# Recurrent layers of a two-block decoder: the output projection accumulates, centred, onto the centred residual in one PSUM bank

## The chip, the cores and the metric

The kernel runs on one core of one Trainium2 chip. The metric is device time in microseconds of one launch, which computes all 4096 tokens. A core has five engines with a queue each, and each runs its queue in order: TensorE (matmul, PE in the profile), VectorE (DVE), ScalarE (ACT), GpSimd (POOL) and SyncE (SP, which only issues DMAs here). They wait for each other through semaphores.

## The reference, cut to what matters

The model is a decoder of two blocks (recurrent layers, cross-attention, a slot-routed feed-forward; then a state-space layer, cross-attention, a mixture of experts). The change touches the first part, four recurrent layers over x of 64 sequences x 64 steps x 128 channels:

```
for l in range(n_layer):                                  # 4 layers
    h = layer_norm(x, ln1_w[l]);  prev = time_shift(h)
    k = (h * mix_k + prev * (1 - mix_k)) @ tm_k_w[l].T    # v, r alike
    r = sigmoid(...)
    wkv = wkv_scan(k, v, time_decay[l], time_first[l])    # running maximum, numerator, denominator
    x = x + (r * wkv) @ tm_o_w[l].T
    h = layer_norm(x, ln2_w[l]);  prev = time_shift(h)
    kk = (h * cmix_k + prev * (1 - cmix_k)) @ cm_k_w[l].T # 512 wide
    vv = square(relu(kk)) @ cm_v_w[l].T
    rr = sigmoid((h * cmix_r + prev * (1 - cmix_r)) @ cm_r_w[l].T)
    x = x + rr * vv
return layer_norm(x, lnf_w)
```

`layer_norm` takes the mean over the channels away before anything else, so a constant added to all channels of a token changes nothing behind it. The residual x of these layers is read by such norms only.

## The kernel before

Channels lie on the 128 partitions, tokens along the free axis. The tokens are worked on in two passes of 2048 (`HALVES`); a pass has four chunks of 512 (`G`), each of 8 sequences. Matmuls are float32, so one of 128 x 128 by 128 x 512 stands in the trace as two records. Chunk g owns two PSUM banks, `A(g)` and `B(g)`, and an x in SBUF, `x_(g)`.

The recurrent stage of a pass runs in nine slots (`SLOTS_RWKV`). In a slot two chunks go through time mixing of a layer (the time pair, `times`) and the other two through channel mixing (the channel pair, `channels`); in the next slot they change places. So the time pair of a slot is the channel pair of the next one. Slot 0 has no channel pair and slot 8 no time pair. Each engine's queue of a slot is written out by hand in `rwkv_tensor`, `rwkv_scalar` and `rwkv_vector`.

A norm takes a matmul with `center` (identity minus 1/128, L283) into A, Square on ScalarE (L293), a matmul with `mean` (L288) into B, Ln and Exp on ScalarE (L298, L301), and on VectorE the product of A, the weight and the reciprocal deviation (L316). Differences (L526) and mixes (L520) follow. All projections of the slot share one line, L399.

Time mixing on VectorE: running maximum (scan, L565), exponents' arguments (L569 to L577), scan of the denominator (L587), its sum (L592), scan of the numerator (L596), bonus times value (L599), numerator (L603), opening by the receptance gate (L615), division (L619). Then TensorE multiplies by the output weights into B (L450), and VectorE adds B to x (L623), which sets `x_ready`. Channel mixing: four hidden parts, each an up-projection (`up`), Relu (L465) and Square (L471) on ScalarE, and a down-projection (`down`) that accumulates in B; then B times the gate (L608) and the sum onto x (L611). The gates are sigmoids on ScalarE (L506 and L509), with a table load ahead of them and another (L510) behind.

The order on TensorE at the end of a slot is

```python
            down(3)
            tn, coming = upcoming(s)
            center_tensor(pe, i, f"tm{tn}", f"cm{tn - 1}" if tn else "load", coming)
            variance_tensor(pe, i, f"tm{tn}", coming)
            for g in times:
                pe.wait_ge(gated, per_layer(i, tl, g))
                mm(B(g), tl, "to", flat("m0", g)).then_inc(attended, 1)
```

so the norm of the channel pair for its next time mixing (`tm`) stands ahead of the output matmul, and the norm of the time pair for its next channel mixing (`cm`) opens the next slot, with a centring matmul that waits for L623. SP reloads the weights of layers 2 and 3 behind the channel sums of layers 0 and 1 (L347), and the x kept for the last residual in the second half of the program (L366 to L370).

Of the kernel before, what the change touches and what calls it, by code (L numbers as in the profile page):

```python
# [15 lines left out]
ALU = mybir.AluOpType  # L16
# [5 lines left out]
G = 4  # L22
# [67 lines left out]

def chunked(*names):
    return [(n, g) for n in names for g in range(G)]
# [3 lines left out]
EVENTS = [chunked("load") + staggered(False) + chunked("rwkv", "n0", "attn0", "n1", "ffn", "n2", "conv"),  # L96
# [20 lines left out]
def program(nc, xT, ctxT, lw_dram, w_dram, slots_dram, outT, res_dram, keep_dram):  # L117
    ctx = ExitStack()
    with ctx:
# [77 lines left out]
        kept_reloaded = [sem(f"kept_reloaded{g}") for g in range(G)]  # L197
# [7 lines left out]
        k_copied, r_gate = sem("k_copied"), sem("r_gate")  # L205
        mx_done, rise_done, e1_arg, e2_arg, e1_done, e2_done = map(
# [4 lines left out]
        log_done, inv_done, opened, gated, attended = map(sem, ["log_done", "inv_done", "opened", "gated", "attended"])  # L211
# [118 lines left out]
        def _(sp):  # L330
# [30 lines left out]
            for g in range(G):  # L361
# [3 lines left out]
                sp.sem_inc(kept_reloaded[g], 16)  # L365
            for i in range(HALVES):  # L366
                if i < last:
                    for g in range(G):
                        sp.wait_ge(x_ready, ev(i, "mlp", g))
                        sp.dma_start(xin_(g), keep_dram[:, g * CH:(g + 1) * CH]).then_inc(kept_reloaded[g], 16)  # L370
# [20 lines left out]

        def upcoming(s):
            return slot(s + 1)[:2] if s + 1 < SLOTS_RWKV else (0, ())

        def rwkv_tensor(pe, i, s):
# [23 lines left out]
            center_tensor(pe, i, f"cm{cl}", f"tm{cl}", channels)  # L419
# [39 lines left out]
        def rwkv_scalar(act, i, s):  # L459
# [40 lines left out]
            square(3)  # L500
# [42 lines left out]
        def rwkv_vector(dve, i, s):  # L543
# [50 lines left out]
            for g in times:  # L594
                dve.wait_ge(ev_done, per_layer(i, tl, g))
                nc.vector.tensor_tensor_scan(padded("nu", g), padded("e1", g), padded("vs", g), 0.0,  # L596
                                             ALU.mult, ALU.add).then_inc(num_done, 1)
            for g in times:
# [6 lines left out]
            for g in channels:  # L605
                dve.wait_ge(ffn_out, per_layer(i, cl, g))
                dve.wait_ge(rr_gate, per_layer(i, cl, g))
                nc.vector.tensor_tensor(flat("sq", g), B(g), flat("m2", g), ALU.mult).then_inc(cm_prod, 1)  # L608
# [1204 lines left out]
```

## Time and profile before

| | us |
|---|---|
| median of 3 runs | 1918.59 |
| lowest and highest run | 1916.66, 1918.78 |
| profiled execution | 1916.64 |
| its span, first to last instruction | 1914.7 |
| busy in the span: PE, DVE, ACT | 1617.3, 1243.3, 1139.3 |
| mean granted TensorE clock | 0.931 |

A row of the timeline gives the start from the beginning of the span, the busy time, engine, line, operation, output and inputs with their shapes, and how many instructions of one form follow each other; a square bracket at the end is the idle time of the engine before the row and what released it. The granted clock is the share of TensorE's full 2.4 GHz; 0.50 is its other level, 1.2 GHz.

### The profile page before, as it was taken

Reading aid. Unit: us, or ns where it says so; the run is one execution under the profiler, and the core shown is the slowest. Engines: PE = TensorE matmul, PEld = TensorE weight load, DVE = VectorE, ACT = ScalarE, POOL = GpSimd, SP = SyncE. Lnnn points to the kernel's source line nnn. Section 1 sums busy time; section 2 is a strip of 40 time slices with the busy share of each in tenths; the row PEclk is TensorE's granted clock in tenths of the full one; section 3 lists DMA queues with packets and bytes.
Section 4 is the critical chain, followed back from the end, with each engine's and each line's share of the span. In section 5 each row is a group of like instructions: output and inputs, shape, how many; then the busy total and the mean of one; then the engine's idle time right before and its main releaser. Section 6 shows DMA issues by size and latency. Waiting matters only on the chain.

```text
span 1914.7 us, 26060 instructions
## 1 busy us (share of the span) xinstructions
PE 1617.3 (84%) x9064; PEld 755.1 (39%) x9064; DVE 1243.3 (65%) x1959; ACT 1139.3 (60%) x1994; POOL 161.5 (8%) x116
## 2 busy tenths in 40 slices
PE   4888887797799997689888779779999779788978
PEld 1333333354445542233333326445554225443543
DVE  6898885585655426699888568555543659534953
ACT  4777765365477764377776536557776346534653
POOL 0000000272000000000000037100000003000300
PEclk8999998999799998799999889889999799999999
DMA  4000000000000003000000000000000000100000
GB/s 155 1 18 1 19 1 0 1 2 2 1 1 1 1 12 113 1 1 18 6 13 1 0 1 2 1 0 1 1 1 21 23 23 2 45 23 1 2 1 23
DMA packets 7761, 25.79 MB, mean 13 GB/s; under 512 B 848, under 2 KB 1104, under 8 KB 6992
## 3 DMA queue, kind: packets, MB, share of 16 engines
q1 hardware_dynamic: 7632, 24.07, 3.5%
q8 instruction: 80, 1.31, 0.3%
q14 instruction: 49, 0.40, 0.1%
HBM read 18.83 MB, written 4.19 MB: 12 GB/s over the span
## 4 chain that ended last, share of the span: by engine, by line
PE 53%; DVE 20%; issue 13%; ACT 10%; POOL 3%; DVEq 0%; DMA 0%; ACTq 0%; POOLq 0%; SPq 0%
PE banks_upper L1084 7%; PE banks_upper L288 6%; PE banks_lower L283 5%; DVE b_m L520 4%; PE banks_upper L939 3%; PE banks_upper L399 2%; DVE b_mx L565 2%; ACT b_rs L298 2%; PE banks_lower L1100 2%; PE banks_upper L740 2%; PE banks_upper L941 2%; PE banks_lower L727 2%; PE banks_lower L1453 2%; ACT b_rs L301 2%; PE banks_lower L399 2%
## 5 line engine op out<-in xcount | busy, mean ns | idle before, releaser
L399 PE MATMUL banks_lower<-b_m,layer_weights 128*128 128x512 f32 x448 | 229.0, 642 | 65.7 <-DVE b_m L520 63.0
L283 PE MATMUL banks_lower<-x,wts 128*128 128x512 f32 x288 | 162.4, 693 | 66.8 <-DVE x L611 26.6
L1161 ACT ACTIVATE b_vs<-banks_upper 128x512 f32<-128x512 f32 x256 | 139.5, 600 | 106.2 <-PE banks_upper L941 105.8
L293 ACT ACTIVATE b_sq<-banks_lower 128x512 f32<-128x512 f32 x144 | 83.3, 595 | 181.1 <-PE banks_lower L283 181.1
L288 PE MATMUL banks_upper<-b_sq,wts 128*128 128x512 f32 x288 | 147.5, 636 | 22.8 <-ACT b_sq L293 22.8
L399 PEld LDWEIGHTS banks_lower<-b_m,layer_weights 128*128 128x128 f32 x448 | 85.6, 199 | 194.2 <-DVE b_m L520 104.5
L1084 PE MATMUL banks_upper<-b_vs,b_m 128*64 128x512 f32 x512 | 138.8, 616 | 0.5
L298 ACT ACTIVATE b_rs<-banks_upper,wts 128x512 f32<-128x512 f32 x144 | 98.9, 687 | 51.1 <-PE banks_upper L288 51.1
L283 PEld LDWEIGHTS banks_lower<-x,wts 128*128 128x128 f32 x288 | 56.7, 213 | 159.0 <-DVE x L611 41.4
L520 DVE SCALAR_TENSOR_TENSOR b_m<-b_sq,layer_weights,b_hp 128x512 f32<-128x512 f32 x160 | 110.1, 747 | 0.0
L837 POOL TENSOR_TENSOR b_m<-b_m,b_sq 128x512 f32<-128x512 f32 x8 | 9.9, 1273 | 1045.2 <-DVE b_sq L872 1045.2
L288 PEld LDWEIGHTS banks_upper<-b_sq,wts 128*128 128x128 f32 x288 | 49.4, 200 | 119.6 <-ACT b_sq L293 107.2
L828 POOL TENSOR_TENSOR b_m<-b_m,wts 128x512 f32<-128x512 f32 x32 | 37.1, 1160 | 545.5 <-DVE b_m L876 506.6
L301 ACT ACTIVATE b_rs<-b_rs 128x512 f32<-128x512 f32 x144 | 81.9, 619 | 0.0
L324 DVE TENSOR_TENSOR x<-banks_lower,b_rs 128x512 f32<-128x512 f32 x48 | 31.2, 685 | 72.9 <-ACT b_rs L301 72.9
L399 PE MATMUL banks_upper<-b_m,layer_weights 128*128 128x512 f32 x128 | 69.6, 671 | 10.3 <-DVE b_m L619 10.3
L814 ACT ACTIVATE b_nu<-banks_upper 64x128 f32<-64x128 f32 x128 | 34.4, 269 | 67.6 <-PE banks_upper L763 64.8
L939 PE MATMUL banks_upper<-soft_x_hi,dispatch_hi 64*128 64x512 f32 x256 | 71.4, 504 | 1.3 <-DVE dispatch_lo L1236 1.3
L939 PEld LDWEIGHTS banks_upper<-soft_x_hi,dispatch_hi 64*128 64x128 f32 x256 | 28.9, 186 | 104.0 <-issue 54.2
L802 ACT ACTIVATE b_kp<-b_kp 128x1024 f32<-128x1024 f32 x44 | 46.4, 1055 | 38.8 <-POOL b_kp L848 29.7
L727 PE MATMUL banks_lower<-b_m 64*64 64x512 f32 x256 | 39.3, 686 | 26.2 <-POOL b_m L828 18.3
L316 DVE SCALAR_TENSOR_TENSOR b_hp<-banks_lower,layer_weights,b_rs 128x512 f32<-128x512 f32 x64 | 45.0, 745 | 23.1 <-ACT b_rs L301 23.1
(291 smaller groups left out, 3475.3 us busy)
## 6 DMA issues: line engine op xcount, KB each, us to landing
layer_weights<-layer_w SPq DMA_DIRECT2D x8, 836.5 KB, 5.5
context<-ctxT SPq DMA_DIRECT2D x4, 1024.0 KB, 8.8
wts<-w SPq DMA_DIRECT2D x1, 2300.0 KB, 13.7
x_in<-xT SPq DMA_DIRECT2D x8, 256.0 KB, 6.1
outT<-x SPq DMA_DIRECT2D x8, 256.0 KB, 2.1
kept<-x_in SPq DMA_DIRECT2D x4, 256.0 KB, 2.4
residual<-x SPq DMA_DIRECT2D x4, 256.0 KB, 2.1
b_kp<-x SPq DMA_DIRECT2D x4, 256.0 KB, 2.3
```

What stands on the lines that cost most here:

```text
L283: nc.tensor.matmul(A(g), W("center"), x_(g), start=True, stop=True).then_inc(centered, 1)
L288: nc.tensor.matmul(B(g), W("mean"), flat("sq", g), start=True, stop=True).then_inc(var_done, 1)
L293: nc.scalar.activation(flat("sq", g), A(g), ACT.Square).then_inc(squared, 1)
L298: nc.scalar.activation(flat("rs", g), B(g), ACT.Ln, bias=W("eps")).then_inc(ln_logged, 1)
L301: nc.scalar.activation(flat("rs", g), flat("rs", g), ACT.Exp, scale=-0.5).then_inc(rstd_done, 1)
L399: return nc.tensor.matmul(out, lwt[l % 2][:, LW[name]:LW[name] + P], rhs, start=start, stop=stop)
L520: return nc.vector.scalar_tensor_tensor(by_seq(flat(dst, g)), by_seq(flat("sq", g)), par(l, name), seqs("hp", g, 1), ALU.mult, ALU.add)
L727: m = nc.tensor.matmul(s_bank(p, hh)[SEQ * b:SEQ * b + SEQ, :], q_(g)[SEQ * hh:SEQ * hh + SEQ, t + SEQ * b:t + SEQ * b + SEQ], kblk(p)[SEQ ...
L802: nc.scalar.activation(prob(r), prob(r), ACT.Exp, scale=DK ** -0.5).then_inc(exp_done, 1)
L939: nc.tensor.matmul(out, a, b, start=True, stop=False)
L1084: nc.tensor.matmul(banks[7][SEQ * b:SEQ * b + SEQ, :], ect_(p)[:, P * c + SEQ * b:P * c + SEQ * b + SEQ], h_(n), start=(c == 0), stop=(c = ...
L1161: nc.scalar.activation(h_(n), banks[4 + n % 3][:, :], ACT.Gelu).then_inc(gelu_done, 1)
```

## The change

The output projection of the time mixing no longer goes through VectorE and a new centring matmul. On the host the output weights are packed untransposed. Once per layer TensorE multiplies them with `center`, and ScalarE copies the product over them, so that they give a centred output. At the end of a slot TensorE centres the x of the time pair into A behind the receptance gate (the last reader of A), ahead of the next pair's norm; the output matmul then accumulates onto it (`start=False`) and counts as the centring of the `cm` norm. ScalarE copies A back to x between Square and Ln of that norm, so x is kept centred. The sum L623 and the `cm` centring are gone, with their events (`EVENTS` keeps only the channel sums of the stage).

Two more moves: the square of the last hidden part goes from ScalarE to VectorE, ahead of the channel product; and the two numerator steps (L599, L603) go from before the channel product to behind the channel sum. Last, the four semaphores of the reloaded x become one, on which the reader waits for all four.

```diff
         def down(j):
             for g in channels:
-                pe.wait_ge(sq_done, per_hidden(i, cl, g, j))
+                if j < HJ - 1:
+                    pe.wait_ge(sq_done, per_square(i, cl, g, j))
+                else:
+                    pe.wait_ge(last_sq, per_layer(i, cl, g))
...
-            center_tensor(pe, i, f"cm{cl}", f"tm{cl}", channels)
             variance_tensor(pe, i, f"cm{cl}", channels)
...
+            if times == (0, 1):
+                mm(B(0)[:, 0:P], tl, "to", W("center")).then_inc(o_product, 1)
             up(0)
+            if times == (0, 1):
+                pe.wait_ge(o_centered, i * LAYERS + (tl + 1))
...
             down(3)
+            for g in times:
+                pe.wait_ge(r_gate, per_layer(i, tl, g))
+                nc.tensor.matmul(A(g), W("center"), x_(g), start=True, stop=False)
             tn, coming = upcoming(s)
             center_tensor(pe, i, f"tm{tn}", f"cm{tn - 1}" if tn else "load", coming)
             variance_tensor(pe, i, f"tm{tn}", coming)
             for g in times:
                 pe.wait_ge(gated, per_layer(i, tl, g))
-                mm(B(g), tl, "to", flat("m0", g)).then_inc(attended, 1)
+                mm(A(g), tl, "to", flat("m0", g), start=False).then_inc(centered, 1)
...
             square_scalar(act, i, f"cm{cl}", channels)
+            for g in channels:
+                nc.scalar.activation(x_(g), A(g), ACT.Copy).then_inc(x_copied, 1)
             rstd_scalar(act, i, f"cm{cl}", channels)
             for g in times:
                 act.wait_ge(keys, per_layer(i, tl, g))
                 nc.scalar.activation(seqs("kp", g), by_seq(A(g)), ACT.Copy).then_inc(k_copied, 1)
+            if times == (0, 1):
+                act.wait_ge(o_product, i * LAYERS + (tl + 1))
+                nc.scalar.activation(lwt[tl % 2][:, LW["to"]:LW["to"] + P], B(0)[:, 0:P],
+                                     ACT.Copy).then_inc(o_centered, 1)
...
             relu(3)
-            square(3)
...
-            for g in times:
-                nc.vector.tensor_tensor(flat("m0", g), flat("E", g), B(g), ALU.mult).then_inc(bv_done, 1)
-            for g in times:
-                dve.wait_ge(bv_done, per_layer(i, tl, g))
-                dve.wait_ge(num_done, per_layer(i, tl, g))
-                nc.vector.tensor_tensor(by_seq(flat("m0", g)), by_seq(flat("m0", g)), seqs("nu", g, 1),
-                                        ALU.add).then_inc(nn_done, 1)
+            for g in channels:
+                dve.wait_ge(relud, per_hidden(i, cl, g, HJ - 1))
+                nc.vector.tensor_tensor(flat(HIDDEN[3], g), flat(HIDDEN[3], g), flat(HIDDEN[3], g), ALU.mult).then_inc(last_sq, 1)
             for g in channels:
                 dve.wait_ge(ffn_out, per_layer(i, cl, g))
                 dve.wait_ge(rr_gate, per_layer(i, cl, g))
                 nc.vector.tensor_tensor(flat("sq", g), B(g), flat("m2", g), ALU.mult).then_inc(cm_prod, 1)
             for g in channels:
                 dve.wait_ge(cm_prod, per_layer(i, cl, g))
+                dve.wait_ge(x_copied, per_layer(i, cl, g))
                 nc.vector.tensor_tensor(x_(g), x_(g), flat("sq", g), ALU.add).then_inc(x_ready, 1)
+            for g in times:
+                nc.vector.tensor_tensor(flat("m0", g), flat("E", g), B(g), ALU.mult).then_inc(bv_done, 1)
+            for g in times:
+                dve.wait_ge(bv_done, per_layer(i, tl, g))
+                dve.wait_ge(num_done, per_layer(i, tl, g))
+                nc.vector.tensor_tensor(by_seq(flat("m0", g)), by_seq(flat("m0", g)), seqs("nu", g, 1),
+                                        ALU.add).then_inc(nn_done, 1)
...
             tn, coming = upcoming(s)
-            for g in times:
-                dve.wait_ge(attended, per_layer(i, tl, g))
-                nc.vector.tensor_tensor(x_(g), x_(g), B(g), ALU.add).then_inc(x_ready, 1)
...
-                dve.wait_ge(kept_reloaded[g], i * 16 + 16)
+                dve.wait_ge(kept_reloaded, i * (G * 16) + G * 16)
...
-        cols = [t("tm_k_w").T, t("tm_v_w").T, t("tm_r_w").T, t("tm_o_w").T, t("cm_r_w").T, t("cm_k_w").T]
+        cols = [t("tm_k_w").T, t("tm_v_w").T, t("tm_r_w").T, t("tm_o_w"), t("cm_r_w").T, t("cm_k_w").T]
```

## Rows read from the trace of the kernel before

**Rows 1.** Windows of slots: us, busy us (x instructions) by engine, granted clock, DMA, GB/s.

```profile
56.47:280.02 223.55, 193.51 (x410) 75.99 (x409) 199.75 (x306) 161.60 (x280) 0.00 (x0) 0.95 0.03 8
92.94:129.41 36.47, 32.65 (x71) 12.92 (x70) 33.08 (x51) 26.89 (x47) 0.00 (x0) 0.95 0.07 24
129.41:167.57 38.16, 31.97 (x69) 12.42 (x67) 33.49 (x52) 26.98 (x48) 0.00 (x0) 0.96 0.00 1
280.02:317.17 37.15, 27.99 (x59) 10.92 (x57) 29.23 (x45) 23.18 (x41) 0.00 (x0) 0.91 0.00 0
817.51:1041.07 223.56, 193.52 (x410) 75.98 (x409) 199.78 (x307) 161.62 (x280) 0.00 (x0) 0.95 0.03 8
```

**Rows 2.** Windows, first and last of six half-clock stretches in slots 1 to 6.

```profile
59.84:63.25 3.41, 3.41 (x4) 1.46 (x5) 3.41 (x5) 0.60 (x1) 0.00 (x0) 0.50 0.00 0
...
268.06:271.47 3.41, 3.41 (x5) 1.31 (x5) 2.76 (x5) 1.13 (x2) 0.00 (x0) 0.50 0.00 0
```

**Rows 3.** Timeline of slot 2, from the numerator scan on.

```profile
111.15 2.37 DVE L596 TENSOR_TENSOR_SCAN b_nu<-b_e,b_vs 128x520 f32<-128x520 f32 x2
...
113.63 1.88 PE L399 MATMUL banks_lower<-b_m,layer_weights 128*128 128x512 f32 x4
...
115.35 1.88 PE L399 MATMUL banks_upper<-b_de,layer_weights 128*128 128x512 f32 x4
...
116.96 1.29 DVE L608 TENSOR_TENSOR b_sq<-banks_upper,b_m 128x512 f32<-128x512 f32 x2 [1.06 <-ACT b_m L506]
...
118.17 1.28 DVE L611 TENSOR_TENSOR x<-x,b_sq 128x512 f32<-128x512 f32 x2
...
118.90 1.98 PE L283 MATMUL banks_lower<-x,wts 128*128 128x512 f32 x4 [1.68 <-DVE x L611]
...
120.07 0.60 ACT L293 ACTIVATE b_sq<-banks_lower 128x512 f32<-128x512 f32 x1 [0.44 <-PE banks_lower L283]
120.57 1.29 DVE L619 TENSOR_TENSOR b_m<-b_m 128x512 f32<-128x512 f32 x2
...
122.54 1.88 PE L399 MATMUL banks_upper<-b_m,layer_weights 128*128 128x512 f32 x4
...
123.32 1.14 ACT L301 ACTIVATE b_rs<-b_rs 128x512 f32<-128x512 f32 x2
123.60 0.69 DVE L623 TENSOR_TENSOR x<-x,banks_upper 128x512 f32<-128x512 f32 x1 [1.74 <-PE banks_upper L399]
...
125.50 0.60 ACT L293 ACTIVATE b_sq<-banks_lower 128x512 f32<-128x512 f32 x1 [1.04 <-PE banks_lower L283]
...
129.41 1.41 DVE L316 SCALAR_TENSOR_TENSOR b_hp<-banks_lower,layer_weights,b_rs 128x512 f32<-128x512 f32 x2 [0.42 <-ACT b_rs L301]
```

**Rows 4.** Timeline of slot 3, from the numerator scan on.

```profile
147.63 2.37 DVE L596 TENSOR_TENSOR_SCAN b_nu<-b_e,b_vs 128x520 f32<-128x520 f32 x2
...
149.23 1.15 ACT L471 ACTIVATE b_de<-b_de 128x512 f32<-128x512 f32 x2
...
150.27 1.15 ACT L503 ACTIVATE b_m<-b_m 128x512 f32<-128x512 f32 x2
...
150.73 1.88 PE L399 MATMUL banks_upper<-b_de,layer_weights 128*128 128x512 f32 x4
...
152.73 1.09 ACT L506 ACTIVATE b_m<-banks_lower 128x512 f32<-128x512 f32 x2
153.43 1.29 DVE L608 TENSOR_TENSOR b_sq<-banks_upper,b_m 128x512 f32<-128x512 f32 x2 [1.06 <-ACT b_m L506]
...
155.37 3.68 PE L283 MATMUL banks_lower<-x,wts 128*128 128x512 f32 x4 [2.76 <-DVE x L611]
```

**Rows 5.** Timeline of TensorE: first up-projections of slots 2 and 3.

```profile
96.27 2.71 PE L399 MATMUL banks_lower<-b_m,layer_weights 128*128 128x512 f32 x4 [1.91 <-DVE b_m L520]
...
132.74 1.98 PE L399 MATMUL banks_lower<-b_m,layer_weights 128*128 128x512 f32 x4 [2.37 <-DVE b_m L520]
```

**Rows 6.** Timeline of ScalarE, slot 0: the receptance gate.

```profile
42.95 1.08 ACT L509 ACTIVATE b_m<-banks_lower 128x512 f32<-128x512 f32 x2
```

More of the change, by code:

```diff
@@ L88, in staggered, with staggered_channels @@
     return order
+def staggered_channels():
+    return [n for n in staggered(False) if n[0].startswith("cm")]
 def chunked(*names):
     return [(n, g) for n in names for g in range(G)]
-EVENTS = [chunked("load") + staggered(False) + chunked("rwkv", "n0", "attn0", "n1", "ffn", "n2", "conv"),
+EVENTS = [chunked("load") + staggered_channels() + chunked("rwkv", "n0", "attn0", "n1", "ffn", "n2", "conv"),
           chunked("ssm", "mlp", "n3", "attn1", "n4", "moe", "n5")]
@@ L196, in program @@
         x_reloaded = [sem(f"x_reloaded{g}") for g in range(G)]
-        kept_reloaded = [sem(f"kept_reloaded{g}") for g in range(G)]
+        kept_reloaded = sem("kept_reloaded")
         x_ready = sem("x_ready")
@@ L205, in program @@
         k_copied, r_gate = sem("k_copied"), sem("r_gate")
+        o_product, o_centered, x_copied = sem("o_product"), sem("o_centered"), sem("x_copied")
+        last_sq = sem("last_sq")
         mx_done, rise_done, e1_arg, e2_arg, e1_done, e2_done = map(
@@ L210, in program @@
         bv_done, nn_done, dn_done = sem("bv_done"), sem("nn_done"), sem("dn_done")
-        log_done, inv_done, opened, gated, attended = map(sem, ["log_done", "inv_done", "opened", "gated", "attended"])
+        log_done, inv_done, opened, gated = map(sem, ["log_done", "inv_done", "opened", "gated"])
         ck_mixed, cr_mixed, hidden, relud, sq_done, ffn_out, recept2, rr_gate, cm_prod = map(
@@ L364, in _ @@
                 sp.sem_inc(x_reloaded[g], 16)
-                sp.sem_inc(kept_reloaded[g], 16)
+                sp.sem_inc(kept_reloaded, 16)
             for i in range(HALVES):
@@ L369, in _ @@
                         sp.wait_ge(x_ready, ev(i, "mlp", g))
-                        sp.dma_start(xin_(g), keep_dram[:, g * CH:(g + 1) * CH]).then_inc(kept_reloaded[g], 16)
+                        sp.dma_start(xin_(g), keep_dram[:, g * CH:(g + 1) * CH]).then_inc(kept_reloaded, 16)
                     sp.wait_ge(x_ready, ev(i, "attn1", G - 1))
@@ L390, in per_hidden, with per_square @@
             return i * (LAYERS * G * HJ) + (l * G * HJ + (g // 2) * (2 * HJ) + j * 2 + g % 2 + 1)
+        def per_square(i, l, g, j):
+            last = HJ - 1
+            return i * (LAYERS * G * last) + (l * G * last + (g // 2) * (2 * last) + j * 2 + g % 2 + 1)
         def upcoming(s):
@@ L597, in rwkv_vector @@
                                              ALU.mult, ALU.add).then_inc(num_done, 1)
+            for g in channels:
+                dve.wait_ge(relud, per_hidden(i, cl, g, HJ - 1))
+                nc.vector.tensor_tensor(flat(HIDDEN[3], g), flat(HIDDEN[3], g), flat(HIDDEN[3], g), ALU.mult).then_inc(last_sq, 1)
+            for g in channels:
+                dve.wait_ge(ffn_out, per_layer(i, cl, g))
+                dve.wait_ge(rr_gate, per_layer(i, cl, g))
+                nc.vector.tensor_tensor(flat("sq", g), B(g), flat("m2", g), ALU.mult).then_inc(cm_prod, 1)
+            for g in channels:
+                dve.wait_ge(cm_prod, per_layer(i, cl, g))
+                dve.wait_ge(x_copied, per_layer(i, cl, g))
+                nc.vector.tensor_tensor(x_(g), x_(g), flat("sq", g), ALU.add).then_inc(x_ready, 1)
             for g in times:
@@ L604, in rwkv_vector @@
                                         ALU.add).then_inc(nn_done, 1)
[L605 to L608, printed above, removed]
-            for g in channels:
-                dve.wait_ge(cm_prod, per_layer(i, cl, g))
-                nc.vector.tensor_tensor(x_(g), x_(g), flat("sq", g), ALU.add).then_inc(x_ready, 1)
             for g in times:
```

## The prediction

> **What bounds the kernel now.** I read the busy shares by slot first, then the timeline of two slots, then the granted clock. The diff touches the recurrent stage, nine slots long, which runs twice. I count a slot from the first channel-mixing normalisation on VectorE (L316) to the next one. From that of slot 1 to that of slot 7 the first pass takes 223.55 us and the second 223.56; slot 7 itself takes 37.15 [rows 1]. VectorE is the fullest engine, 33.08 us busy in a slot of 36.47, but it is not the whole bound: the reader should look for its waits.
>
> Take the time from the start of the numerator scan (L596, 111.15) in slot 2 [rows 3]. VectorE's channel product (L608) starts at +5.81 after a wait of 1.06 on ScalarE's gate. The channel sum (L611) starts at +7.02, the gated product (L619) at +9.42. TensorE takes the output matmul at +11.39; VectorE, 1.74 idle, adds it to x at +12.45 (L623). Then come centring matmul, square, mean matmul, Ln and Exp, and the next L316 starts at +18.26, after 0.42 more. From there to the next scan (129.41 to 147.63) [rows 3, 4] VectorE does not stop: 18.22. So a slot is 18.22 of VectorE work and 18.26 of a chain through all three engines, and only the second half is open to a gain.
>
> There are two kinds of slot. In slot 2 the granted clock fell to 0.50 (1.2 of 2.4 GHz) ahead of the first up-projection, where TensorE had idled 1.91 us: its four matmuls there took 2.71 [rows 5]. It is then behind, its last down-projection comes at +4.20, and it idles only 1.68 before the next centring (118.90) [rows 3]. I call this a late slot; it takes 36.47. Slot 3 waited 2.37 ahead of the up-projection [rows 5] and did not lose its clock there; its down-projection is at +3.10, it idles 2.76 before the centring, and there the clock falls [rows 4]; the next L316 (167.57, where the window of the slot ends) comes at +19.94, and the slot takes 38.16 [rows 1]. I call this an early slot. Slots 1 to 6 hold six such half-clock stretches in the first pass, of which the first and the last are shown [rows 2], three at each place: slots 1, 2, 5 late, 3, 4, 6 early.
>
> **The change, part by part.** Start to start, a pair of two-operand 128x512 operations on VectorE costs 1.20 (118.17 to 120.57 is two pairs), a 128x512 matmul 0.86 (113.63 to 115.35 is two), ScalarE 0.60, or 0.55 back to back (1.09 the pair); a matmul's result is there 1.06 (VectorE) to 1.17 (ScalarE) after its start [rows 3, 4].
>
> *Square off ScalarE.* The square held 149.23 to 150.27, so Exp, table load and the sigmoids behind it come 1.04 earlier: 152.73 becomes 151.69, and L608, which followed by 0.70, could start at +4.76 in an early slot [rows 4]. In a late slot the down-projection decides: 115.35 + 1.06 is +5.26, its second chunk +6.12 [rows 3].
>
> *Square onto VectorE.* One pair, 1.20, right behind the scan pair (2.3), so done at +3.5, in time for the down-projection's matmuls at +3.10 and +3.96 (first chunk ready at +3.0). The two sums L623 go, 2 x 0.69. VectorE's work changes by about -0.15 a slot. The trace has no square of this kind on VectorE; it is a two-operand product and I bound it by 0.69 on both sides (L623, L608). *The Trainium skill (Perfetto Trace Analysis, "Optimizing Scalar/DVE Operations") advises the other direction, from a saturated VectorE to ScalarE. By that rule the move would cost its 1.20 a slot; by the rows it fills part of a wait that VectorE has at this place anyway.*
>
> *Numerator behind the channel sum.* Product, sum, the two numerator steps and the opening follow each other, five pairs, 6.0. The first gated product ends at 4.76 + 6.0 + 0.69 = +11.45 (early); in a late slot the second product waits 0.25 more for its matmul, and with the sum at +6.72 it is +12.2. Before it was +10.1. This step loses 1.3 to 2.1; it was covered, as TensorE took it only at +11.39 [rows 3].
>
> *One bank.* TensorE now centres the time pair's x itself, behind the gate of ScalarE (third sigmoid, 151.69 + 1.09 + 0.55 = 153.3), ahead of the next pair's centring, which so starts at 155.03 (early; 155.37 before) or, behind the down-projection, at 118.79 (late; 118.90 before). It costs nothing there: TensorE was idle. The output matmul then lands on it and is already the centred x. Gone from the chain are the sum on VectorE and the centring matmul, 0.69 + 1.17 with their hand-overs: from L623's start (123.60) to the square (125.50), 1.9 [rows 3].
>
> *The new chain, early.* Next pair: centring 155.03, Exp 4.42 later (118.90 to 123.32), ScalarE free 1.1 after that: +12.9. Output matmul +11.5, result +12.65, so ScalarE decides: squares +12.9 and +13.5, mean matmuls +13.5 and +14.4, copies of x +14.0 to +15.1, Ln +15.1 and +15.65, Exp +16.25, L316 at **+16.9**. *Late:* matmul +12.2, result +13.4 and +14.25, squares there, copies +14.85 to +15.9, Ln, Ln, Exp +17.0, L316 at **+17.65**. The copies cost 0.1 (early) to 0.35 (late) of this; behind a mean matmul (1.17) they are covered. VectorE meanwhile does normalisation, difference and mix of the next pair and waits about 0.5 to 1.
>
> So a slot becomes 18.22 + 16.9 = 35.1 or 18.22 + 17.65 = 35.9, from 38.1 and 36.47. The early one gains twice: 1.4 from the chain, 1.7 because the centring of the time pair fills the 2.76 idle and the clock does not fall.
>
> *How many are late.* The idle ahead of the up-projection remains: its waits hang on L316, the mix before it starts earlier, and the walk gives 2.4 to 2.6 where rows show 1.91 and 2.37. At these lengths the rows show one fall and one slot without. I take four of six late. *The Trainium skill (TensorE: Matmul & The Clock Gate, "What's actually happening") says that the activity window runs free of the program. By that, which slots are late would be chance, any of the cases from none to six; the trace agrees in so far as 1.91 idle lost the clock and 2.37 kept it.*
>
> *Output weights.* Once a layer: a 128-column matmul, a wait of TensorE for ScalarE's 128x128 copy, the value projections queued behind. Both are under the 512-column prices, 0.86 and 0.60. Cover: the idle of TensorE ahead of the up-projection, 1.9 at least [rows 5]. I take 0; uncovered, 1.5 x 8 = 12 us.
>
> *Edges.* Slot 0: the next pair's centring now stands behind the gate (sigmoids at 42.95 [rows 6]), where TensorE comes from a long idle at half clock; the walk to L316 (56.47) gives from 0.2 less to 1.2 more; I take +0.4. Slot 7 to 8 has no next pair; TensorE idles some 4 us, and the output matmuls run at half clock as before: -0.3 (to -2 with the clock kept). Slot 8 is bound by TensorE's queue: 0. Fewer x events, one semaphore for the kept x (waited for as a whole, filled long before), the transposed packing on the host: 0; no transfer is added or moved.
>
> **The sum.** Six slots: 4 x 35.87 + 2 x 35.12 = 213.7 against 223.55: 9.8 a pass, less 0.1 at the edges; two passes 19.5. The profiled execution took 1916.64 (span 1914.7): 1897.1. The median of the runs is 1.95 above that: **1899.0**.
>
> **Rivals.**
> 1. *All late:* clock lost ahead of every up-projection: 6 x 35.87 = 215.2, 8.3 a pass, less up to 1.2 in slot 0: gain 15 to 17, 1902 to 1904. For: the idle there grows. Chance 0.14.
> 2. *None late:* 6 x 35.12 = 210.7, 12.8 a pass, with slot 7 keeping its clock up to 15: gain 26 to 30, 1889 to 1893. Against: three of six lost it before. Chance 0.10.
> 3. *VectorE is the bound:* then only its work counts, -0.15 x 14 slots = -2 us, 1916.5, no change. For: 33.08 of 36.47. Against: its 3.4 us of waits, which the change addresses. Chance 0.06. The advice of the Trainium skill quoted at the square (same page and section) would be right in this case.
> 4. *Slower: both falls in one slot.* If TensorE, after losing its clock ahead of the up-projection, loses it again between down-projection and output matmul (it now waits there for a later gated product), a slot costs 35.9 + 1.65 = 37.5; six make 225.1, slot 0 adds 1.2: some 2.7 a pass, 1924. It decides from an average slot of 37.3. Against: no slot of before has both, and the wait ahead of the output matmul is 0.5 to 1.1. Chance 0.08.
>
> **Numbers.** Forecast (two to five late) 0.62, its own range 1893 to 1903. The range for 8 in 10 takes in rivals 1 and 2: 1888 to 1906. Runs differ by 2 us, 0.1%; 0.2% (3.8 us) is about what can be told from no change. Faster 0.86, same 0.06, slower 0.08.
>
> **What would show it.** L608 at +4.8 or +5.3 behind L596; the gated product at +10.8 to +11.5; no half clock at the centring; L316 at +16.9 or +17.7, with ScalarE's two copies between square and Ln; 18.2 from L316 to L596 unchanged. I am wrong if the output matmul waits longer for the gated product than 1.2, if the clock falls at a new place, or if slot 0 loses more than 2 us.

## The result, and the profile after

The change made the kernel faster: 1886.82 us, the median of four runs (1882.02 to 1893.75), against 1918.68 (1916.66 to 1919.22); the ratio is 0.9839 with an interval of 0.9818 to 0.9859. That is 1.6%. The forecast was 1899.0 with a range from 1888 to 1906: the direction was right, the gain of 31.9 us was 12.3 us more than forecast, and the time lies 1.2 us below the range. The profiled execution after took 1882.02, its span 1880.2; 34.5 us of span are to be explained. Two things are new at once. The slots are shorter, much as walked through, and the runs of one program differ by 11.7 us where those of before differed by 2.6.

Windows of the kernel after, columns as in [rows 1]: slots 1 to 6 of the first pass together, slots 1, 2, 4 and 7 of it, and slots 1 to 6 of the second pass. A slot is cut as before, at the first channel-mixing normalisation (now L323).

```profile
55.26:266.91 211.65, 188.67 (x416) 75.11 (x415) 199.28 (x307) 159.53 (x283) 0.00 (x0) 0.98 0.03 9
55.26:91.03 35.77, 32.07 (x70) 12.89 (x69) 33.47 (x53) 26.70 (x48) 0.00 (x0) 0.95 0.00 0
91.03:126.05 35.02, 31.17 (x72) 12.41 (x71) 32.99 (x50) 26.55 (x48) 0.00 (x0) 1.00 0.07 25
161.09:196.86 35.77, 32.70 (x73) 13.35 (x71) 32.99 (x51) 26.66 (x48) 0.00 (x0) 0.95 0.08 25
266.91:304.05 37.14, 29.05 (x59) 11.63 (x57) 29.14 (x44) 23.11 (x41) 0.00 (x0) 0.91 0.00 0
799.36:1011.02 211.66, 188.68 (x416) 75.14 (x415) 199.29 (x307) 159.56 (x283) 0.00 (x0) 0.98 0.03 9
```

Slots 1 to 6 take 211.65 us a pass where they took 223.55 [rows 1], 11.90 less in each pass. There are still two kinds: 35.02 at a full granted clock, and 35.77 with a stretch at half clock. VectorE is as busy as it was (199.28 against 199.75); TensorE's busy time fell from 193.51 to 188.67.

The half-clock stretches in and behind these six slots, by windows of the kernel after; the last one lies in slot 7:

```profile
59.40:62.81 3.41, 3.41 (x5) 1.37 (x5) 3.41 (x5) 1.75 (x4) 0.00 (x0) 0.50 0.00 0
165.20:168.61 3.41, 3.41 (x5) 1.42 (x5) 3.41 (x5) 1.70 (x4) 0.00 (x0) 0.50 0.00 0
271.02:274.43 3.41, 3.41 (x5) 1.43 (x5) 3.41 (x5) 1.70 (x4) 0.00 (x0) 0.50 0.00 0
```

Before there were six in slots 1 to 6 [rows 2]; now there are two, both at a first up-projection, in slots 1 and 4. None is left at a centring.

Slot 2 of after, an early slot, from the numerator scan on; it answers to [rows 3] and [rows 4]:

```profile
109.25 2.36 DVE L621 TENSOR_TENSOR_SCAN b_nu<-b_e,b_vs 128x520 f32<-128x520 f32 x2
...
111.53 1.26 DVE L625 TENSOR_TENSOR b_de<-b_de 128x512 f32<-128x512 f32 x2
...
114.01 1.29 DVE L629 TENSOR_TENSOR b_sq<-banks_upper,b_m 128x512 f32<-128x512 f32 x2 [1.22 <-ACT b_m L531]
...
114.94 1.98 PE L464 MATMUL banks_lower<-x,wts 128*128 128x512 f32 x4 [0.71 <-ACT b_m L534]
...
116.76 1.88 PE L290 MATMUL banks_lower<-x,wts 128*128 128x512 f32 x4
...
120.02 1.28 DVE L648 TENSOR_TENSOR b_m<-b_m 128x512 f32<-128x512 f32 x2
...
120.75 1.98 PE L410 MATMUL banks_lower<-b_m,layer_weights 128*128 128x512 f32 x4 [0.31 <-DVE b_m L648]
...
122.11 1.26 ACT L300 ACTIVATE b_sq<-banks_lower 128x512 f32<-128x512 f32 x2
...
123.27 1.08 ACT L499 ACTIVATE x<-banks_lower 128x512 f32<-128x512 f32 x2
...
124.22 1.28 ACT L305 ACTIVATE b_rs<-banks_upper,wts 128x512 f32<-128x512 f32 x2
...
125.36 1.18 ACT L308 ACTIVATE b_rs<-b_rs 128x512 f32<-128x512 f32 x2
...
126.05 0.75 DVE L323 SCALAR_TENSOR_TENSOR b_hp<-banks_lower,layer_weights,b_rs 128x512 f32<-128x512 f32 x1 [0.39 <-ACT b_rs L308]
```

Counted from the scan: the square (L625) stands at +2.28, the channel product (L629) at +4.76, the centring of the time pair's x (L464) at +5.69 after 0.71 of idle, the gated product (L648) at +10.77, the output matmul at +11.50, the square on the bank at +12.86, the copies of x at +14.02, Ln at +14.97, and the next L323 at +16.80. The clock holds through the centring, where TensorE had idled 2.76 before [rows 4].

Slot 4 of after, a late slot:

```profile
179.30 2.36 DVE L621 TENSOR_TENSOR_SCAN b_nu<-b_e,b_vs 128x520 f32<-128x520 f32 x2
...
183.49 1.88 PE L410 MATMUL banks_upper<-b_de,layer_weights 128*128 128x512 f32 x4
...
184.55 0.69 DVE L629 TENSOR_TENSOR b_sq<-banks_upper,b_m 128x512 f32<-128x512 f32 x1 [1.70 <-PE banks_upper L410]
...
191.56 1.98 PE L410 MATMUL banks_lower<-b_m,layer_weights 128*128 128x512 f32 x4 [0.94 <-DVE b_m L648]
...
196.86 0.75 DVE L323 SCALAR_TENSOR_TENSOR b_hp<-banks_lower,layer_weights,b_rs 128x512 f32<-128x512 f32 x1 [0.91 <-ACT b_rs L308]
```

Here the last down-projection comes at +4.19, VectorE's product waits for TensorE and not for the gate (+5.25), the output matmul comes at +12.26 and L323 at +17.56.

The first up-projections of slots 1, 3, 4, 5 and 6 on TensorE; the bracket is the idle time ahead of each:

```profile
58.58 2.18 PE L410 MATMUL banks_lower<-b_m,layer_weights 128*128 128x512 f32 x3 [2.30 <-DVE b_m L545]
...
129.38 1.13 PE L410 MATMUL banks_lower<-b_m,layer_weights 128*128 128x512 f32 x2 [2.35 <-DVE b_m L545]
...
164.41 2.20 PE L410 MATMUL banks_lower<-b_m,layer_weights 128*128 128x512 f32 x3 [2.13 <-DVE b_m L545]
...
200.18 1.13 PE L410 MATMUL banks_lower<-b_m,layer_weights 128*128 128x512 f32 x2 [2.85 <-DVE b_m L545]
235.21 1.13 PE L410 MATMUL banks_lower<-b_m,layer_weights 128*128 128x512 f32 x2 [2.12 <-DVE b_m L545]
```

Slot 4 lost the clock behind 2.13 us of idle, while slots 5 and 6 kept it behind 2.85 and 2.12. Between 2.1 and 2.9 us, the length of the idle does not decide which slot falls.

The rest of the gain lies behind the recurrent stages, where of the diff only the merged wait for the kept x stands. Windows from the first sum behind the first recurrent stage (L1688; L1714 after) to the second stage, and from the same sum behind the second stage to the end of the span; of the kernel before:

```profile
349.40:775.80 426.40, 370.48 (x2456) 186.93 (x2456) 239.17 (x378) 246.90 (x434) 62.96 (x40) 0.93 0.04 15
1110.50:1914.70 804.20, 696.52 (x5484) 351.77 (x5484) 455.43 (x723) 436.95 (x783) 98.29 (x72) 0.94 0.03 10
```

and of the kernel after:

```profile
335.80:757.50 421.70, 367.51 (x2456) 185.72 (x2456) 238.94 (x378) 246.90 (x434) 62.98 (x40) 0.94 0.04 15
1079.90:1880.20 800.30, 694.65 (x5484) 350.82 (x5484) 455.22 (x723) 436.94 (x783) 98.83 (x72) 0.94 0.03 10
```

The counts of instructions are the same to the last one. The time is 4.7 and 3.9 us less. By the granted clock of these windows, the two parts hold 148.3 us at half clock after and 158.5 before.

### The profile page after: what moved, and what is told of

Same layout as the page of the kernel before. It is cut to its first block, busy times and chain, and to the rows that moved or that the text cites. A ratio compares the mean times of both kernels' runs of the same rounds, so it can differ in the third digit from the quotient of the medians.

```text
span 1880.2 us, 26276 instructions
## 1 busy us (share of the span) xinstructions
PE 1599.4 (85%) x9080; PEld 751.0 (40%) x9080; DVE 1242.0 (66%) x1959; ACT 1134.8 (60%) x2002; POOL 162.0 (9%) x116
## 3 DMA queue, kind: packets, MB, share of 16 engines
HBM read 18.83 MB, written 4.19 MB: 12 GB/s over the span
## 4 chain that ended last, share of the span: by engine, by line
PE 57%; DVE 16%; issue 13%; ACT 9%; POOL 3%; DMA 0%; DVEq 0%; ACTq 0%; POOLq 0%; SPq 0%
PE banks_lower L410 7%; PE banks_upper L1110 7%; PE banks_upper L295 5%; PE banks_upper L410 4%; PE banks_upper L965 3%; PE banks_lower L290 3%; ACT b_rs L305 2%; DVE b_m L545 2%; PE banks_upper L766 2%; PE banks_lower L753 2%; ACT b_rs L308 2%; PE banks_lower L1126 2%; PE banks_upper L967 2%; PE banks_lower L1479 2%; PE banks_lower L1487 2%
## 5 line engine op out<-in xcount | busy, mean ns | idle before, releaser
L410 PE MATMUL banks_lower<-b_m,layer_weights 128*128 128x512 f32 x512 | 259.5, 637 | 79.3 <-DVE b_m L545 61.4
L410 PEld LDWEIGHTS banks_lower<-b_m,layer_weights 128*128 128x128 f32 x512 | 96.1, 196 | 222.3 <-DVE b_m L545 98.6
L290 PE MATMUL banks_lower<-x,wts 128*128 128x512 f32 x224 | 118.4, 655 | 38.2 <-DVE x L1405 14.1
L290 PEld LDWEIGHTS banks_lower<-x,wts 128*128 128x128 f32 x224 | 44.4, 206 | 100.4 <-issue 43.7
L323 DVE SCALAR_TENSOR_TENSOR b_hp<-banks_lower,layer_weights,b_rs 128x512 f32<-128x512 f32 x64 | 45.1, 746 | 41.1 <-ACT b_rs L308 41.1
L1260 DVE CAST dispatch_hi<-banks_lower 128x512 fp32r<-128x512 f32 x32 | 22.1, 692 | 57.6 <-PE banks_lower L1077 57.6
```

Source lines behind the costliest of these rows:

```text
L290: nc.tensor.matmul(A(g), W("center"), x_(g), start=True, stop=True).then_inc(centered, 1)
L410: return nc.tensor.matmul(out, lwt[l % 2][:, LW[name]:LW[name] + P], rhs, start=start, stop=stop)
```

## The experiments

The theory behind them: the gain is a shorter chain plus fewer losses of TensorE's clock, and how many losses fall into one execution shifts with the alignment, which the forecast had as a fixed count. Against it stand, edit by edit, that the bank alone did it, that a moved step was worth what the walk gave it, and that the clock had no part. All slots are counted as above; "late" and "early" as in the prediction.

**The square back on ScalarE** (square_scalar), all else as after:

```diff
             relu(3)
+            for g in channels:
+                act.wait_ge(relud, per_hidden(i, cl, g, HJ - 1))
+                nc.scalar.activation(flat(HIDDEN[3], g), flat(HIDDEN[3], g), ACT.Square).then_inc(last_sq, 1)
...
-            for g in channels:
-                dve.wait_ge(relud, per_hidden(i, cl, g, HJ - 1))
-                nc.vector.tensor_tensor(flat(HIDDEN[3], g), ..., ALU.mult).then_inc(last_sq, 1)
```

> The changed kernel with the last hidden square back on ScalarE; nothing else undone. My walk: the gate's sigmoid comes 1.04 us later again, so the channel product starts at +5.8 after the numerator scan (4.8 in the changed kernel, early slot), the first gated product ends at +12.5, and the next channel-mixing normalisation comes at +17.9 in early and late slots (changed kernel: 16.8 and 17.55). About 1 us a slot, 10 us in all over two passes: near 1897. Rival (VectorE is the bound, the move onto it costs its 1.20 us a slot): without the square on VectorE the kernel is some 14 us faster than the changed one, near 1873.

Measured: 1900.24 us (1898.31 to 1903.68), 0.9907 of before [0.9884, 0.9930]. Its VectorE in slot 2, and the windows of slots 2 and 3:

```profile
116.79 1.29 DVE L629 TENSOR_TENSOR b_sq<-banks_upper,b_m 128x512 f32<-128x512 f32 x2 [3.44 <-ACT b_m L534]
```

```profile
92.78:128.84 36.06, 32.63 (x72) 13.21 (x71) 31.81 (x48) 27.59 (x50) 0.00 (x0) 0.95 0.07 24
128.84:164.91 36.07, 31.01 (x70) 12.17 (x69) 32.23 (x51) 27.64 (x50) 0.00 (x0) 1.00 0.00 1
```

VectorE has 1.2 us less work in a slot and waits 3.44 for the gate. The product stands at +5.80 in every slot, the next norm at +17.85, and a slot with a fall takes what one without takes: the late gate covers it. The kernel is 13 to 17 us slower than after (1886.82 and 1883.67). Of the 16.6 us between the two profiled spans, slots 1 to 6 show 9.5, eight early ones at 1.04 and four late ones at 0.29; that is what the square on VectorE is worth there. Another 4.2 lie in the parts behind the recurrent stages, which this edit does not touch.

**Both numerator steps back ahead of the product** (numerator_first), all else as after: the two loops of bonus and numerator move from behind the channel sum to behind the last square.

> The changed kernel with the two numerator steps back ahead of the channel product (behind the square on VectorE). My walk: the channel product starts at +5.9, the first gated product ends at +10.2, the output matmul waits for the next pair's mean matmuls instead (+11.4), and the next normalisation comes at +17.25 in both kinds of slot: 0.4 us later than in an early slot of the changed kernel, 0.3 earlier than in a late one; 2 us or less in all, within the spread of the runs (1882 to 1894). Rival (the order of the numerator is what pays): 1 us or more a slot, 1900 or above.

Measured: 1882.19 us (1877.35 to 1885.03), 0.9812 [0.9790, 0.9835], no different from after. Product at +5.87, next norm at +17.16 in every slot: 0.34 more than an early slot of after, 0.40 less than a late one. In slot 7 the next norm comes at +17.21 and +15.51, where after has +18.93 in both passes. The move of the numerator earned nothing in the time, and in slot 7, where no next pair's norm covers the later gated product, it cost 1.7 and 3.4 us.

**The bank alone** (bank_only): after, with the square on ScalarE and the numerator ahead, as in the two above.

> Only the output projection onto the centred x in one bank, both moves (square, numerator) undone. My walk: channel product +5.8, the centring of the next pair +8.45 behind that of the time pair, ScalarE free at +14.0, next normalisation at +18.0 in both kinds of slot, with no half clock at the centring: slots of 36.2 against 35.0 (changed) and 36.5 to 38.2 (before). About 12 us slower than the changed kernel, 1899, so the bank alone brings more than half of the gain, most of it through the clock. Rival (the bank alone brings it all, the moves are nothing): 1887.

Measured: 1893.08 us (1890.43 to 1894.71), 0.9867 [0.9848, 0.9887]. All slots 36.02, the next norm at +17.80, no half clock at a centring, slot 7 at +15.44. The bank alone gives 25.7 us against the runs of before beside it (1918.80). Between bank_only and numerator_first, which differ by the square alone, lie 10.9 us.

**The two moves without the bank** (moves_only): the kernel before with the square on VectorE, the numerator behind the sum, and the one semaphore for the kept x.

> The kernel before with the two moves only (square on VectorE, numerator behind the channel sum) and the merged semaphore; the output projection still goes through VectorE and a new centring. My walk: first gated product at +11.45 (early) or +12.2 (late) now stands in the chain ahead of the output matmul, and the next normalisation comes at +18.4 (early, without half clock at the centring, where TensorE idles 1.7 instead of 2.76) or +19.1 (late); before 19.9 and 18.26. Between 3 and 8 us faster than before, 1911 to 1916. Rival (the moves bring the gain by themselves): below 1900.

Measured: 1923.48 us (1920.18 to 1924.67, ten runs), 1.0025 [1.0015, 1.0035]: a little slower than before. TensorE and VectorE at the end of its slot 3, and the window of slots 1 to 6:

```profile
155.52 1.98 PE L284 MATMUL banks_lower<-x,wts 128*128 128x512 f32 x4 [1.38 <-DVE x L614]
...
160.33 1.98 PE L404 MATMUL banks_upper<-b_m,layer_weights 128*128 128x512 f32 x4 [1.01 <-DVE b_m L629]
161.49 0.69 DVE L633 TENSOR_TENSOR x<-x,banks_upper 128x512 f32<-128x512 f32 x1 [0.62 <-PE banks_upper L404]
```

```profile
55.84:279.68 223.84, 193.09 (x410) 74.82 (x409) 207.43 (x319) 155.39 (x268) 0.00 (x0) 0.96 0.02 8
```

The offsets were as walked, +18.49 in an early slot and +19.24 in late ones, but of slots 1 to 6 one was early in the first pass (slot 2) and none in the second. The earlier product gives nothing there, and the output matmul waits 1.01 for a gated product that comes later. The expected gain was a miss: I had again set the number of late slots, and it came out otherwise. And I had left slot 7 out: there the output matmul waits 6.19 us for the gated product, the next norm comes at +21.38 and +21.30 (before: +18.93 and +19.00), and of the 5.9 us that this profile's span is longer, 4.8 lie in that slot.

**The clock alone, in the kernel before** (before_filled): two matmuls in every slot from 1 on, whose result is thrown away, in the idle between the last down-projection and the centring.

```diff
             down(3)
+            if s:
+                for g in times:
+                    pe.wait_ge(bv_done, per_layer(i, tl, g))
+                    nc.tensor.matmul(B(g), W("center"), x_(g), start=True, stop=True)
```

> The kernel before plus two centring matmuls a slot, from slot 1 on, whose results are thrown away: they run in TensorE's idle time between the last down-projection and the next pair's centring, into the bank that the bonus has just been read from. They change no data and delay nothing by my walk. My theory (half of an early slot's gain is the clock that no longer falls at the centring): no half clock there any more, the next normalisation at +18.26 in all slots, 36.47 each, 4.7 us less a pass, about 10 us less in all: 1909. Rival (the clock falls are harmless or move to another place of the slot): 1919, early slots still above 38.

Measured: 1903.99 us (1902.07 to 1904.54), 0.9929 [0.9912, 0.9946]. The added matmuls and the centring behind them in slot 2, and the window of slots 1 to 6:

```profile
116.32 1.88 PE L448 MATMUL banks_upper<-x,wts 128*128 128x512 f32 x4
...
118.16 1.98 PE L283 MATMUL banks_lower<-x,wts 128*128 128x512 f32 x4
```

```profile
55.73:274.53 218.80, 198.88 (x434) 78.68 (x433) 199.74 (x306) 161.65 (x280) 0.00 (x0) 0.98 0.03 8
```

Nothing of the chain is shorter. Every slot takes 36.47, whether the clock falls ahead of its first up-projection (granted clock 0.95 in slots 1, 2 and 5) or nowhere (1.00 in slots 3, 4 and 6), and it falls at no centring: 4.75 us a pass in slots 1 to 6, the norm behind slot 7 1.8 us sooner, 13.1 us in all. So about 13 of the 32 us can be had without the change, by keeping the clock at one place.

**The clock in the kernel after** (after_filled): the same two matmuls, in the idle ahead of the first up-projection.

```diff
                 mm(A(g), tl, "tk", flat("m0", g)).then_inc(keys, 1)
+            if s:
+                for g in times:
+                    nc.tensor.matmul(B(g), W("center"), x_(g), start=True, stop=True)
```

> The changed kernel plus two thrown-away centring matmuls a slot, from slot 1 on, between the key and the first up-projection, where TensorE idles 2.1 to 2.85 us. My theory (late slots come from the half clock at the up-projection alone): no half clock there, the channel product at +4.76 and the next normalisation at +16.8 in all of slots 1 to 6, so 0.75 us less in each slot that was late (two of six a pass): 3 us in all, hard to see in the time, plain in the slots. Rival (TensorE is late for want of throughput, and more matmuls make it later): product at +5.3 or later in every slot, 5 us or more slower.

Measured: 1877.17 us (1875.00 to 1877.59), 0.9784 [0.9767, 0.9802]. The added matmuls and the up-projection of slot 3, and the window of slots 1 to 6:

```profile
127.43 1.88 PE L441 MATMUL banks_upper<-x,wts 128*128 128x512 f32 x4
129.94 1.98 PE L410 MATMUL banks_lower<-b_m,layer_weights 128*128 128x512 f32 x4 [0.63 <-DVE b_m L548]
```

```profile
56.55:266.73 210.18, 197.03 (x440) 78.35 (x439) 199.26 (x306) 159.76 (x283) 0.00 (x0) 1.00 0.03 9
```

All six slots are early and take 35.03. The runs lie within 2.6 us of each other again.

**Only the bonus product back ahead** (bonus_first): L635 moves behind the last square; the numerator's sum stays behind the channel sum.

> The changed kernel with only the first of the two numerator steps (bonus times value) put back ahead of the channel product, where VectorE waits 1.2 us anyway; the second stays behind the channel sum. My walk: product still at +4.76 to +4.8 (early) and +5.26 (late), first gated product at +10.3 to +10.6 instead of +11.45 and +12.1, next normalisation at +16.8 (early) and +17.1 (late), and slot 7, where the output matmul waits for nothing but the gated product, 1.2 us or more shorter. About 4 us faster than the changed kernel and 2 to 4 faster than with both steps ahead: near 1880. Rival (the order of the numerator does not matter, the 1882 of the kernel with both steps ahead was chance): the same as the changed kernel, 1887.

Measured: 1875.95 us (1875.75 to 1884.21), 0.9796 [0.9768, 0.9824]. Early slots 34.98 with the next norm at +16.77, late ones 35.10 at +16.89: a late slot costs 0.12 here, not 0.75, as the gated product no longer has five pairs in front of it. In slot 7 the next norm comes at +16.37 and +17.00 (after: +18.93). The interval overlaps with that of after_again, taken beside the same runs of before (0.9820 [0.9803, 0.9836]); the slots show the gain, the times do not.

**The change once more, unaltered** (after_again):

> The changed kernel unaltered, for a second trace and more times. My theory (the parts of the program that the change does not touch gained some 8 us in the first trace because half-clock stretches fell elsewhere): the slots repeat (35.0 and 35.8, one in three late), the time between 1882 and 1894, and where it is longer than in the first trace the difference lies outside the recurrent stage and goes with the time at half clock, about 0.6 us for each us more. Rival (the untouched parts are really shorter by 8 us): they take the same as in the first trace to 1 us.

Measured: 1883.67 us (1882.28 to 1891.05), 0.9820 [0.9803, 0.9836]. Its profiled execution was the longest of its four, 1891.05 with a span of 1889.2. Timeline rows of its slot 3, and the window of the half-clock stretch there:

```profile
130.54 3.78 PE L410 MATMUL banks_lower<-b_m,layer_weights 128*128 128x512 f32 x4 [2.86 <-DVE b_m L545]
...
152.05 0.69 DVE L629 TENSOR_TENSOR b_sq<-banks_upper,b_m 128x512 f32<-128x512 f32 x1 [2.97 <-PE banks_upper L410]
...
164.37 0.75 DVE L323 SCALAR_TENSOR_TENSOR b_hp<-banks_lower,layer_weights,b_rs 128x512 f32<-128x512 f32 x1 [0.44 <-ACT b_rs L308]
```

```profile
129.92:136.74 6.82, 6.20 (x8) 2.59 (x9) 6.82 (x11) 2.23 (x4) 0.00 (x0) 0.50 0.00 0
```

Slots 2 and 6 of the first pass are late here, and slot 3 stays at half clock for 6.82 us in one piece; its product comes at +6.55 and its next norm at +18.87. Slot 5 of the second pass does the same. The first profile had none like it. The parts behind the recurrent stages:

```profile
338.80:762.90 424.10, 370.06 (x2456) 186.97 (x2456) 239.12 (x378) 247.01 (x434) 62.96 (x40) 0.93 0.04 15
1086.40:1889.20 802.80, 695.57 (x5484) 351.37 (x5484) 455.41 (x723) 437.16 (x783) 98.29 (x72) 0.94 0.03 10
```

One program thus gave a gain of 34.5 us of span in one profile and 25.5 in the other: 25.9 against 21.8 in the recurrent stages with what stands ahead of them, and 8.6 against 3.7 behind them. A section of those parts in which nothing was edited, in the state-space layer of the second pass; windows of before, of after and of after_again:

```profile
1498.75:1536.04 37.29, 29.77 (x49) 10.15 (x48) 18.80 (x26) 12.62 (x18) 0.00 (x0) 0.77 0.04 14
1467.07:1501.76 34.69, 27.09 (x49) 8.98 (x48) 18.70 (x26) 12.62 (x18) 0.00 (x0) 0.85 0.04 15
1473.24:1510.54 37.30, 29.78 (x49) 10.20 (x48) 18.81 (x26) 12.63 (x18) 0.00 (x0) 0.77 0.04 14
```

The same instructions take 37.3 us at a granted clock of 0.77, in before and in this profile of the change, and 34.7 at 0.85 in the other profile of the change. So this difference goes with the clock and not with the edit. All in all those parts hold 155.0 us at half clock here, 3.5 less than in before, and take 3.7 less. Between the two profiles of the changed kernel they differ by 4.9 us for 6.7 us at half clock, 0.7 for each where I had expected 0.6. The sum at half clock does not give the time alone: in before_filled they hold 6.8 less than in before and take only 0.3 less. The other 4.1 of the 9.0 us between the two spans lie in the recurrent stages, whose slots I had expected to repeat.

**Fills at all the idle places of the stage** (idle_filled): bonus_first with the matmuls of after_filled, and on top of them six in slot 0 behind the last down-projection, three in slot 7 ahead of the output matmul, and four in slot 8 ahead of the first up-projection.

> The version with the bonus product ahead of the channel product, plus thrown-away matmuls in TensorE's four long idle stretches of the recurrent stage: two ahead of each first up-projection (slots 1 to 7), six behind the receptance projection of slot 0, three ahead of slot 7's output matmul, four ahead of slot 8's up-projections. My theory (what is left of the clock's cost in the stage sits in these stretches): every slot at +4.77 and +16.8, slot 0 about 1 us shorter, slot 7 at +15.5 or less, slot 8's eight up-projections 3.6 us instead of 5.5 to 6.5; some 5 us less a pass than the same version unfilled, so 1866 to 1870, and a smaller spread. Rival (the clock falls elsewhere instead, or the extra matmuls delay the real ones): 1876 or more.

Measured: 1869.41 us (1866.54 to 1869.74, five runs), 0.9748 [0.9728, 0.9767], the fastest of all. The window of slots 1 to 6, every slot 34.98:

```profile
53.95:263.85 209.90, 195.35 (x439) 78.68 (x438) 199.43 (x306) 159.76 (x283) 0.00 (x0) 1.00 0.03 9
```

Slot 0's next norm comes at +14.82 (after: +16.31), slot 7's at +15.63 (after: +18.93).

**Without the copies of x** (no_copy). This kernel leaves out ScalarE's two copies of the centred sum back to x, and VectorE's wait for them, so the residual keeps an older value and the computation is another one:

```diff
             square_scalar(act, i, f"cm{cl}", channels)
-            for g in channels:
-                nc.scalar.activation(x_(g), A(g), ACT.Copy).then_inc(x_copied, 1)
             rstd_scalar(act, i, f"cm{cl}", channels)
```

> The changed kernel without ScalarE's two copies of the centred sum back to x, and without VectorE's wait for them; x stays at its older value, so the data differ from there on. My walk: Ln starts behind the mean matmul at once, the next normalisation comes at +16.7 instead of +16.8 in early slots and at +17.2 instead of +17.55 in late ones: 0.1 to 0.4 us a slot, 2 to 4 us in all. Rival (two copies of 0.55 us on the chain cost their full 1.1 us a slot): 14 us.

Measured: 1888.49 us (1884.58 to 1890.26), 0.9853 [0.9831, 0.9876], no better than after. The next norm comes at +16.77 in early slots (0.05 less) and at +17.34 in late ones (0.22 less). The copies cost next to nothing, and the 2 to 4 us that I expected in the time did not show beside the spread of the runs.

## Why the prediction was right or wrong

By its own steps, the profiled execution against the forecast, both passes together:

| step | forecast, us gained | first profile after |
|---|---|---|
| slots 1 to 6 | 19.6 | 23.8 |
| slot 0 | -0.8 | 1.1 |
| slot 7 | 0.6 | 0.1 |
| slot 8 | 0 | 1.0 |
| what the diff leaves alone | 0 | 8.6 |
| sum (of rounded rows) | 19.4 | 34.6 |

*The chain: right.* Product at +4.76 and +5.25 (forecast +4.76 and +5.26), output matmul at +11.50 (+11.5) and +12.26 (+12.2), next norm at +16.80 and +17.56 (+16.9 and +17.65); the way from L323 to the next scan is 18.21 (126.05 to 144.26; 18.22). A slot was 35.03 or 35.77 where I had 35.12 and 35.87: 0.1 too long each, 1.2 us in both passes. The output weights were covered, as taken: slot 2, which multiplies and copies them, takes 35.02, and slot 3, which does not, 35.03.

*The square: right.* It fills VectorE's wait. With it back on ScalarE, VectorE's wait grows to 3.44 and the kernel is 13 to 17 us longer, 9.5 of it in slots 1 to 6. The Trainium skill (Perfetto Trace Analysis, "Optimizing Scalar/DVE Operations") has the offload go from a saturated VectorE to ScalarE. These runs do not agree for this place, where the fuller engine had a wait to fill and the other one stood on the path.

*The bank: right in its mechanism.* bank_only shows both halves: the shorter chain and the clock kept at the centring. before_filled prices the second half by itself: 9.5 us in slots 1 to 6, and 3.7 in slot 7, of which the changed kernel has nothing, as its slot 7 still takes 37.14.

*The numerator: right in its offsets, and a step that earned nothing.* The gated product comes at +10.77 (forecast about +10.8) and is covered in an early slot; in a late one the output matmul waits 0.94 for it, and ScalarE's chain does not hide that. In slot 7 it hides nothing: the prediction gave that slot a gain of 0.3, and numerator_first shows that the move cost 1.7 and 3.4 there. numerator_first is no slower in all, and bonus_first takes the loss of a late slot from 0.75 to 0.12.

*How many are late: wrong.* "I take four of six late" was the step that failed first. The profile shows two of six in each pass, worth 0.75 each, 3.0 us; with two late the forecast would have been 1896.0. Idle of 2.1 to 2.9 us came out both ways in one pass, so no count could be read from two rows of before. In the first profile the falls of slots 1, 4 and 7 begin 105.8 us apart, three slots (35.03 + 35.03 + 35.77 = 105.83); in the second profile they lie elsewhere. The Trainium skill (TensorE: Matmul & The Clock Gate, "What's actually happening") has the activity window run free of the program; the two profiles agree. I quoted that sentence and then still took one count.

*The rest at nothing: wrong, and the larger part.* The prediction put the parts behind the recurrent stages at nothing; they gave 8.6 us in one profile of the change and 3.7 in the other. The instructions are the same; in the section shown at after_again the time goes with the granted clock. Slot 0 was mis-sized too: forecast to lose 0.4, it gained 1.21 in the first pass (55.26 against 56.47) and lost 0.1 in the second; in after_again it gained 0.1 and lost 0.3. TensorE in slot 0 of the first pass, after:

```profile
42.70 3.47 PE L464 MATMUL banks_lower<-x,wts 128*128 128x512 f32 x4 [6.95 <-ACT b_m L534]
46.00 1.88 PE L290 MATMUL banks_lower<-x,wts 128*128 128x512 f32 x4
```

It came from its long idle at half clock, as forecast, and the added centring of the time pair met it (3.47 for four); the next centring behind it ran at full clock. In after_again the two rows take 3.78 and 2.74, so the 1.21 was luck. Why the rest came out in favour of the changed kernel in both profiles is not settled. Cut the same way, before_filled and moves_only take 0.3 and 0.8 us less there than before, and all nine profiles with the bank from 1.9 (bank_only) to 9.3 (after_filled) less. moves_only has the merged wait for the kept x, so that edit alone does not do it; whether the change moves these parts to a place where less is lost, or the draws fell so, stays open.

*The range: wrong in one premise.* "Runs differ by 2 us" held for the three runs of before that I had, and I carried it over to after, whose first four runs differ by 11.7. It is too small for before as well: its 33 runs beside the experiments and the result lie between 1915.11 and 1924.94. Rival 2, no slot late, was given 1889 to 1893; with two late slots a run already reached 1882, since I had charged every rival with a rest of zero. By the spread of 11.7 and the 8.6 us of the rest the lower end belonged near 1880. That the clock is the cause of the spread is likely and not shown. In the four runs of after the mean granted clock is 0.942 in the two of 1882 and 1883 us and 0.937 in that of 1893.75, and with the falls taken out of slots 1 to 6 (after_filled) four runs lie within 2.6 us. But the slots of numerator_first take 35.4 with a fall or without, and its runs still differ by 7.7, so these slots are not the only source.

*The other rivals.* VectorE as the bound would have given no change; slots fell by 2.0 us on average (11.90 over six). The slower case, two losses of clock in one slot, did not come in that form. A double one came in another, 6.82 us in one piece at the up-projection of after_again, and made that slot 37.16 (37.08 in the second pass).

## What to carry to other kernels

Where a trace shows a stretch at half clock, walk the chain for both levels and treat which stretch falls as a draw, over the whole program and not over the edited stage alone: here the code behind the edited stage took 8.6 us less in one profile of the changed kernel and 3.7 less in the other. Before a chain is shortened for the clock's sake, a thrown-away matmul in the idle ahead of the fall tells in one run what the clock is worth there. Work moved onto the fullest engine can pay if it lands in a wait of that engine and shortens the engine that the wait was for; without the bank, and with the numerator moved beside it, it gained nothing.

## What the runs showed that I had not expected

- The same change had runs from 1882.02 to 1893.75, and its profiles differ in which slots lost the clock; with two thrown-away matmuls a slot the runs span 2.6 us.
- A half-clock stretch is 3.41 us long in the rows of slots 1 to 6, and 6.82 in one slot of each pass of after_again, behind an idle of 2.86; an idle of 2.85 in slot 5 of the first profile lost nothing.
- Matmuls whose result nobody reads made both kernels faster: 1917.1 to 1904.0 for before, 1883.7 to 1877.2 for after, and 1876.0 to 1869.4 for after with one step moved back.
